# A graph-network kernel: later loads of kept rows and a message tile for each lane in the layer phases, ranks summed into their table in the order phase

**Profiler page.** One profiled execution on the slowest core, in us unless ns is written; L12 is line 12 of the kernel. 1 busy time (PEld: TensorE's weight loads), 2 busy tenths in 40 slices (PEclk: granted clock), 3 DMA queues, 4 the chain that ended last, 5 costly groups with the idle time before them and its releaser, 6 DMA issues. The chain is left out here.

```text
span 4588.6 us, 74982 instructions
## 1 busy us (share of the span) xinstructions
PE 3426.4 (75%) x14775; PEld 2137.0 (47%) x14775; DVE 2935.2 (64%) x14017; ACT 2343.2 (51%) x6659; POOL 2654.6 (58%) x2628
## 2 busy tenths in 40 slices
PE   3887999999999957657566204398999996377752
PEld 1443666666666535546445103344555554233332
DVE  4886888888888758645455684123666664176641
ACT  2555999999999812234223482222666664122210
POOL 2002888888888657426142351655666665677766
PEclk8998999999999956579678556555999997555555
DMA  0000111111111165469655656422333333433342
GB/s 25 0 0 22 42 43 46 46 46 46 46 43 45 38 110 149 129 148 90 174 120 154 133 116 177 116 73 64 79 80 79 78 80 81 110 92 92 91 108 73
DMA packets 532597, 377.19 MB, mean 82 GB/s; under 512 B 132828, under 2 KB 483455, under 8 KB 532422
## 3 DMA queue, kind: packets, MB, share of 16 engines
q1 hardware_dynamic: 418678, 252.25, 19.5%
q0 software_dynamic: 60944, 97.02, 13.4%
q10 hardware_dynamic: 52800, 26.22, 2.0%
HBM read 217.82 MB, written 159.56 MB: 82 GB/s over the span
## 5 line engine op out<-in xcount | busy, mean ns | idle before, releaser
L1509 POOL TENSOR_TENSOR dense_rstd<-dense_mv,power 125x4 f32<-125x4 f32 x400 | 420.5, 1053 | 468.7 <-DVE dense_mv L1505 466.1
L1531 ACT ACTIVATE dense_h<-dense_x,dense_shift,dense_rstd 125x128 f32<-125x128 f32 x1600 | 658.0, 489 | 47.3 <-DVE dense_shift L1518 47.3
L634 POOL DMA_INDIRECT layer_near<-into,rec_by_dst x200 | 200.4, 1002 | 355.9 <-POOLq L62 223.1
L1499 DVE BATCH_NORM_STATS2 dense_stats<-dense_x 125x6 f32<-125x128 f32 x1600 | 348.9, 281 | 14.0 <-DMA dense_x<-x 3.4
L634 POOL DMA_INDIRECT gru_out<-from,rec_by_dst x200 | 207.6, 1038 | 176.3 <-PE gru_right L1561 152.9
L634 POOL DMA_INDIRECT dense_near<-starts,entry x200 | 226.4, 1132 | 47.7 <-issue 44.3
L634 POOL DMA_INDIRECT enter_x<-x,rec_by_dst x200 | 199.9, 1000 | 86.7 <-issue 56.7
L405 PE MATMUL dense_bank<-ident,dense_h 125*128 125x125 f32 x1600 | 228.6, 274 | 27.3 <-ACT dense_h L1531 25.3
L634 POOL DMA_INDIRECT filter_near<-from,rec_by_dst x200 | 208.6, 1043 | 64.4 <-issue 60.7
L405 PEld LDWEIGHTS dense_bank<-ident,dense_h 125*128 125x128 f32 x1600 | 188.0, 143 | 87.1 <-issue 50.2
L442 PE MATMUL dense_bank<-dense_gT,whhT 128*128 128x500 f32 x400 | 212.5, 613 | 13.5 <-ACT dense_r L506 6.7
(11 more groups left out here) (394 smaller groups left out, 10735.4 us busy)
## 6 DMA issues: line engine op xcount, KB each, us to landing
into<-sums ACTq DMA_DIRECT2D x100, 256.0 KB, 2.8
dense_x<-x SPq DMA_DIRECT2D x100, 224.0 KB
out<-dense_y SPq DMA_DIRECT2D x100, 224.0 KB
sum_msg<-message SPq DMA_DIRECT2D x75, 256.0 KB
kept<-enter_x SPq DMA_DIRECT2D x100, 128.0 KB
message<-layer_message SPq DMA_DIRECT2D x200, 64.0 KB, 2.0
layer_x<-kept SPq DMA_DIRECT2D x100, 128.0 KB
kept<-gru_own SPq DMA_DIRECT2D x100, 128.0 KB
```

Of the source, the lines that this page charges most:

```text
L634: return pool.indirect_dma_start(out=out, out_offset=None, in_=table, in_offset=bass.IndirectOffsetOnAxis(ap=index, axis=0), bounds_check= ...
L1499: last = v.bn_stats(self.stats[l][:, i, 0:6], src[:, i, :])
L1509: return pool.tensor_tensor(self.rstd[l][:, :], self.mv[l][:, :, 1], c.power[0:self.p, 0:self.u], ALU.pow)
L1531: last = self.nc.scalar.activation(out[l][:, i, :], src[:, i, :], ACT.Relu, bias=self.shift[l][:, i:i + 1], scale=self.rstd[l][:, i:i + 1])
```

**Old kernel.**

| what | us |
|---|---|
| median of 3 runs (4582.95 to 4590.02) | 4584.24 |
| the profiled execution, its own time | 4590.29 |
| its span in the profile | 4588.6 |

**Reference program.**

```python
def _sage_layer(x, src, dst, inv_deg, Wl, bl, Wr):
    msg = x[src]
    agg = jax.ops.segment_sum(msg, dst, num_segments=N_NODES) * inv_deg
    return agg @ Wl.T + bl + x @ Wr.T
...
h = x
for i in range(N_LAYERS):
    h = _sage_layer(h, src, dst, inv_deg, W_l[i], b_l[i], W_r[i])
    if i < N_LAYERS - 1:
        h = jax.nn.relu(h)
...
x = x + _L0_gnn_ref(h, edge_index, L0_gnn_W_l, L0_gnn_b_l, L0_gnn_W_r)
```

**Modification.** In the order phase the product's sum is written straight into the column of the rank table, so that the tile `found` and its copy are gone; the DVE program is unrolled, the timetable has 36 slots instead of 9, the ramp is uint16, and a one-hot waits for its lane's previous rank. In the layer phases every lane has a message tile of its own and ACT waits for that lane's own last store; the load of kept rows (layer 2 only) moves from slot 0 to slot 7.

```diff
...
-    DV = ["lo", "hi", "before", "rank", "kept"]
+    DV = ["lo", "hi", "before", "rank"]
     AC = ["turned bf16", "turned f32", "histogram"]
     PE = ["turned", "same", "rank"]
-    STAGES = ["one-hot", "turn", "turned", "same", "before", "snapshot", "add", "look", "keep"]
+    STAGES = timetable(36, {"one-hot": 3, "turn": 5, "turned": 6, "same": 12, "snapshot": 14, "before": 20, "add": 21, "look": 26, "keep": 33})
     n_rounds = TILES // 2
     with ExitStack() as ctx:
         w = Work(nc, ctx, "order", FEW)
...
         weight = w.one("weight", [P, TILES])
         edge = w.one("edge", [P, TILES])
         entry, rank = e.entry, e.rank
-        ramp = w.one("ramp", [P, NHI])
+        ramp = w.one("ramp", [P, NHI], U16)
         earlier = w.one("earlier", [P, P])
         onlo, onloT = w.sb("onlo", [P, P], BF16), w.sb("onloT", [P, P], BF16)
         onloTf = w.sb("onloTf", [P, P])
...
         lesser = w.sb("lesser", [P, P], BF16)
         history = w.sb("history", [P, NHI])
         product = w.sb("product", [P, NHI])
-        found = w.sb("found", [P, 1])
         zero = w.one("zero", [P, NHI])
         zerob = w.one("zerob", [P, NHI], BF16)
         counts = w.one("counts", [P, 2, NHI])
...
                     k, t = l // 2, 2 * j + l % 2
                     if again(j):
                         dve.wait_ge(pe_done[l], count(PE, j - 1, "rank"))
+                        dve.wait_ge(dve_done[l], count(DV, j - 1, "rank"))
                     nc.vector.tensor_scalar(onlo[l][:, :], ramp[:, 0:P], column(lof[:, k], t), None, ALU.is_equal)\
                         .then_inc(dve_done[l], 1)
                     nc.vector.tensor_scalar(onhi[l][:, :], ramp[:, :], column(hif[:, k], t), None, ALU.is_equal)\
...
                     k, t = l // 2, 2 * j + l % 2
                     dve.wait_ge(pe_done[l], count(PE, j, "rank"))
                     if again(j):
-                        dve.wait_ge(dve_done[l], count(DV, j - 1, "kept"))
+                        dve.wait_ge(dve_done[l], count(DV, j - 1, "rank"))
                     nc.vector.tensor_tensor_reduce(product[l][:, :], work[l][:, 0:NHI], onhi[l][:, :], 1.0, 0.0,
-                                                   ALU.mult, ALU.add, found[l][:, :]).then_inc(dve_done[l], 1)
-                    dve.wait_ge(dve_done[l], count(DV, j, "rank"))
-                    nc.vector.tensor_copy(column(rank[:, k], t), found[l][:, :]).then_inc(dve_done[l], 1)
-
-                rounds(dve, STAGES, {"one-hot": onehot, "before": before, "keep": keep}, n_rounds, FEW)
+                                                   ALU.mult, ALU.add, rank[:, k, t:t + 1]).then_inc(dve_done[l], 1)
+
+                rounds(dve, STAGES, {"one-hot": onehot, "before": before, "keep": keep}, n_rounds, FEW, unrolled=True)
                 dve.wait_ge(sums_done, 1)
                 for k in range(2):
...
     DV = ["sum", "own", "x"] if ends else ["sum", "own"]
     AC = ["hT", "message"]
     PE = ["turn", "products"]
-    STAGES = timetable(20, {"load": 0, "sum": 6, "turn": 8, "hT": 10, "products": 12, "own": 15, "store": 17})
+    STAGES = timetable(20, {"load": 0, "sum": 6, "kept": 7, "turn": 8, "hT": 10, "products": 12, "own": 15, "store": 17})
     at = lambda l, j: DEEP * j + l
     partner = lambda l: (l + LANES) % DEEP
     before = lambda l, j: j if l >= LANES else j - 1
     shared = lambda l, j: l >= LANES or again(j)
     with ExitStack() as ctx:
         w = Work(nc, ctx, f"layer{layer}", DEEP)
-        near = w.sb("near", [P, D])
+        near, message = w.sb("near", [P, D]), w.sb("message", [P, D])
         half = lambda name, shape: [w.one(f"{name}{l}", shape, F32) for l in range(LANES)] * 2
-        s, hT, message = half("s", [P, 2, D]), half("hT", [P, 2 * P]), half("message", [P, D])
+        s, hT = half("s", [P, 2, D]), half("hT", [P, 2 * P])
         x0, rows_loaded = (half("x0", [P, 2, D]), w.sems("rows_loaded")) if ends else (None, None)
         bank = [w.bank(f"bank{l}") for l in range(LANES)] * 2
...
                     sp.wait_ge(act_done[l], count(AC, j, "message"))
                     sp.dma_start(tile_rows(d["message"], at(l, j)), message[l][:, :]).then_inc(stored[l], 16)
-                rounds(sp, STAGES, ({"load": load} if ends else {}) | {"store": store}, TILES // DEEP, DEEP)
+                rounds(sp, STAGES, ({"kept": load} if ends else {}) | {"store": store}, TILES // DEEP, DEEP)
                 for l in range(DEEP):
                     sp.wait_ge(stored[l], 16 * TILES // DEEP)
...
                 def send(l, j):
                     act.wait_ge(pe_done[l], count(PE, j, "products"))
-                    if shared(l, j):
-                        act.wait_ge(stored[partner(l)], 16 * (before(l, j) + 1))
+                    if again(j):
+                        act.wait_ge(stored[l], 16 * j)
                     nc.scalar.activation(message[l][:, :], bank[l][:, SENT], ACT.Copy).then_inc(act_done[l], 1)
                 rounds(act, STAGES, {"hT": relu, "own": send}, TILES // DEEP, DEEP)
```

**After the run.**

| what | before | after |
|---|---|---|
| median, us | 4587.13 (4582.95 to 4593.29, 4 runs) | 4467.28 (4465.5 to 4470.15, 4 runs) |
| the profiled execution, its own time | 4590.29 | 4467.79 |
| its span | 4588.6 | 4466.1 |

What follows compares the result with a forecast made beforehand. The prediction took DVE to pace the order loop, SyncE's order to limit layer 2, and gathers to nearly bound layer 1. Savings of 56 + 64 + 3 = 123 us gave 4461 us, range 4425 to 4510.

Steps and rivals of the forecast that it cites:

- about 0.26 us a tile goes: Order loop: without the copy the operation behind it starts about 0.56 us after the product, saving about 0.26 us a tile.
- 0.2 us a round with the loop: Order loop: unrolling the DVE program takes away the 0.2 us at each turn of the loop.
- the uint16 ramp should bring nothing: Order loop: a same-shape compare with uint16 input takes 271 ns against 279 with f32, so no gain.
- PE and ACT have room for 1.3 us a tile, PE with little over: Order loop: PE and ACT can keep up with 1.3 us a tile, PE only just.
- the ring: Layer 2: SyncE's kept-rows load blocks stores, ACT waits for stores, DVE for ACT, POOL for DVE; breaking it saves 64 us.
- about 155 us: Layer 2: its time once later loads and a message tile for each lane are in, instead of 219 us.
- 40 us of DMA work for the kept rows: Layer 2: moving kept rows keeps the queues busy some 40 us more than layer 1's 136 us of gathers.
- Layer 1: 3 us less: Layer 1: already near its gathers, its 25 us of ACT waits mostly hidden, so only 3 us saved.
- The way to the other side: Order loop and layers: code fetch stalls add 0.4 us a tile, 80 us, layers gain nothing: 4608 us; slower 0.03.

**Why the prediction was right in its total and off in its terms.**

The forecast was 4461 us in 4425 to 4510, and 4467 was measured. Its terms were off on both sides and made up for each other: 56 us forecast and 74 measured in the order loop, 64 forecast and 47 measured in layer 2, 3 less forecast and 2 more measured in layer 1. That these errors cancel to within 6 us is luck. That the order loop and layer 2 would bring the gain, and by which ring layer 2 was held, was right.

**The main cause.** Two stretches that follow one another. In the order loop (317.0 to 242.7 us) VectorE's program left its loop: with the copy in both, the loop form took 297.5 us and the unrolled form 251.6, so 46 of the 74 us are the unrolling's. In layer 2 (219.1 to 172.5 us) a ring was opened in which SyncE stood in a load (110.3 us before, 37.2 us after) with stores queued behind it; with the changed order phase and the old layer phases the kernel was 73 us faster than before and layer 2 took 224.4 us, and ACT's wait for stores, 155.3 us there, is zero in the changed kernel.

**Order loop: "about 0.26 us a tile goes" with the copy, and 0.2 us a round with the loop.** This step failed: both terms were mis-sized. (Nor do they give the sum that was written: 0.26 and 0.2 over four tiles are 0.31 us a tile, 62 us, where 0.28 and 56 us stand.) The 0.82 us from product to the operation behind the copy was put down to the copy. Part of it was the loop form: unrolled with the copy still there, the distance is 0.68 us, with the copy gone 0.49. Per tile, unrolling took 0.23 us (297.5 less 251.6 us, over 200 tiles), where 0.05 was forecast. Of these 46 us, some 34 are idle time of VectorE: ahead of a copy into a column that the loop computes it stood 0.14 us, ahead of one into a constant column 0.03 to 0.04 us, and 0.06 us a tile went at the loop's turn. The other 12 are overlap between its operations that the loop form lost (busy 255 against 243 us for the same operations). That register instructions for the computed columns fill these gaps is likely, but the trace lists none. The copy's removal took 9 us in all, 0.04 a tile, from an unrolled program, where VectorE then had 13.1 us of waits for PE; what it would bring in the loop form was not run.

**Order loop: "the uint16 ramp should bring nothing".** Right in time, wrong in reason. With the f32 ramp put back into the changed kernel the loop took 242.8 us, the same. But the compares did become faster: the 391-element one went from 420 to 319 ns, the 128-element one from 279 to 245. The forecast looked at another phase's 128-element compare of 271 ns; at 128 elements the two forms of the ramp lie only 34 ns apart, and the other compare between them. The growth with size tells more: 141 ns for 263 more elements with f32, 74 ns with uint16, a rate near twice as high. The Trainium skill, in "VectorE: DVE Perf Modes", section "What auto-detection actually checks", says that a single-source operation within SBUF can take two elements at a time, and four if all tensors are 16 bits wide and step by one. By that rule the f32 ramp already ran at two and the uint16 one at four, and the trace agrees as far as its 141 and 74 ns show one rate near twice the other. This gain is hidden, as VectorE needs 1.21 us a tile with f32 and the loop takes as much with either ramp (242.7 us over 200 tiles); with the faster compares VectorE waits 13.1 us for PE instead of 2.8.

**Order loop: "PE and ACT have room for 1.3 us a tile, PE with little over".** Right that PE is the next limit, wrong in where it lies: the loop came down to 1.21 us a tile, 18 us below what 1.3 allows, which is the size of the miss. That PE holds it now rests on two things: VectorE waits for PE, and the slower compares of the f32 ramp cost the loop nothing and only used up these waits (13.1 to 2.8 us). PE's busy time alone doesn't show it. For the same matmuls it read 285 us in the kernel before, 264 with loop form and copy, 251 unrolled with the copy (250.81 of 251 us, and yet the loop got 9 us shorter with the copy gone) and 242 after. The new timetable, which the forecast gave nothing, does part of the gain: with the nine slots put back the loop took 250.2 us, and PE's idle time in 200 us of it rose from 1.2 to 5.6 us.

**How the 74 us split.** Back from the changed kernel: copy put back, 8.9 us; the loop form on top of it, 45.9 us; the f32 ramp and the nine slots on top of that, the rest to 317.0, 19.5 us. These last two were not told apart in a kernel with the loop form; in the changed kernel they are worth 0 and 7.5 us. The parts don't simply add, since each hides behind the engine that holds the loop.

**Layer 2: the ring.** Right, and shown. A load of kept rows waited for an addition five slots ahead, stores stood behind it, ACT waited for the store of its partner lane. With message tiles shared again and the later load kept, layer 2 took 180.9 us; with the early load again and own message tiles, 175.5 us; with neither edit 224.4 us, all on one chip. The two edits together took 176.6 us on that chip, in the kernel with the order phase's copy put back. The ring needs both of its links, so each edit alone brings 43 to 49 us and the second adds 4 us or nothing.

**Layer 2: "about 155 us".** Too low by 18 us, and here the forecast's sum doesn't come out of its terms. It set out from layer 1's 136 us and added 40 us of DMA work for the kept rows, which is 176 us and close to the 172.5 measured; no working leads to the 155. Also, 136 us is the time from layer 1's first gather to its last, while the 219 us of layer 2 run to the last message; layer 1 takes 147.6 us by that measure, and 155 left only 7 for the kept rows. The 40 us itself is fair: the transfers other than gathers held the DMA engines for 66 us in layer 2 before (30.3% of 218 us) and 22 us in layer 1 (15.0% of 149 us), 44 more. The DMA share did rise to 0.91, but when half of the kept rows was left out layer 2 still took 170.7 us (178.9 and 182.4 in two kernels of that chip with all rows), so these bytes alone aren't the limit. What the traces show in its place is a new wait, DVE 35.3 us for kept rows, which stayed at 32.4 us with half of them. The likeliest reason is argued and not shown: pairs of lanes share the tile x0, and in the timeline SyncE issues a load within some tenths of a microsecond of the partner's last use (use starts at 2271.98 us and takes 0.42, load is issued at 2272.59), and SyncE still waits 37.2 us for that use. So five loads at most are under way and each turn waits for a landing. A kernel in which every lane has its own x0, with narrower rows to fit in memory, was not tried. Whether it would come down to layer 1's 150 us stays open.

**Layer 1: 3 us less.** This step failed in its sign: layer 1 took 2.4 us more. ACT's waits for stores fell from 30.4 to 11.9 us, but DVE's for gathered rows rose from 50.8 to 66.1 us: the waiting moved to the gathers. The message tiles seem to cost something here: on one chip layer 1 took 153.6 and 154.1 us in the two kernels with shared tiles and 157.4 and 158.1 us in the two with own ones, one profile each. That is a hint and no more. The phases behind layer 2 took 5 us more and the sums between the layers 6 us less, for reasons that were not looked into.

**The way to the other side** was that 50 unrolled rounds stall VectorE on code. That did not happen: in the stretch from 100 to 300 us VectorE's waits without a releaser come to 0.5 us in total. Its other half, that DMA and not SyncE's order held layer 2, fell with the 46.6 us that layer 2 lost while its bytes stayed the same (26.0 and 26.1 MB).

**What to carry to other kernels.**

A distance between starts in a rolled program holds what computed addresses cost as well as the operation that is to be removed; before a gain is put down to the operation, look at the same operation with constant addresses, as here 46 us lay in the loop form and 9 in the copy. When an engine's share is taken down, ask where the next engine's floor lies, and don't take it from its busy time: PE read 285 us busy before and 242 after for the same matmuls, and only its neighbours' waits and an edit that cost nothing showed it as the limit. In a static queue, look for a wait on something later in the timetable than what stands behind it; either of the ring's links, the order in the queue or the shared buffer, opens it. And when several edits share one limit, size them together, since those put in last look worthless.

**What the runs showed of the hardware.**

- In a loop with computed columns, VectorE took 1.49 us a tile where the unrolled form of the same operations took 1.26 us. Ahead of a copy into a computed column it was idle 0.14 us, ahead of one into a constant column 0.03 to 0.04 us, the 8 such copies of the same execution among them. The groups show 43 us of such idle time in the loop; the list of waits has 21 of them.
- PE's busy time for the same matmuls of the order phase read 285, 264, 251 and 242 us in loops of 317, 297.5, 251.6 and 242.7 us, all at a granted clock of 1.00.
- An operation that writes its sum ends with an accumulator read; behind it the next operation starts 0.49 us after the product if it needs nothing of it, and a copy that does need it started 0.61 us after.
- A compare on a uint16 ramp with bf16 output grew by 74 ns for 263 more elements, on an f32 ramp by 141 ns.
- The same 6.56 MB of gathers held the DMA engines 25% of 218 us in layer 2 before and 53.5% of 172 us after, 55 and 92 us, so busy time is no measure of bytes. With half of the kept rows left out, 20 MB moved instead of 26, the DMA share stayed at 0.87 and the stretch got 8 to 12 us shorter.
